# A ring of six state tiles in a selective scan, and its carry columns copied by ScalarE

### Which function is being tuned?

```python
x_dbl = jnp.einsum('bkdl,kcd->bkcl', xs, xproj_w)
dt, Bmat, Cmat = jnp.split(x_dbl, [R, R + N], axis=2)
delta = jax.nn.softplus(jnp.einsum('bkrl,kdr->bkdl', dt, dtproj_w) + dtproj_b[None, :, :, None])
A = -jnp.exp(A_logs)
def step(h, t):
    u_t, d_t, b_t, c_t = t
    h = jnp.exp(d_t[..., None] * A) * h + (d_t * u_t)[..., None] * b_t[:, :, None, :]
    return (h, jnp.einsum('bkdn,bkn->bkd', h, c_t))
_, ys = jax.lax.scan(step, h0, (tm(xs), tm(delta), tm(Bmat), tm(Cmat)))
```

### What was edited?

The h ring grows from four tiles to six; hc keeps four. To make room, four small operands share one tile `rows` at different partitions (which splits the load of `dtw` in two, so that six loads are counted instead of five), and delta is written into `ex` in place of a tile of its own; the Abs result goes to `low`, and the first softplus exponential waits until the delta in `ex` has been used and stored. The carry columns of each pair of steps are copied by ScalarE, behind the exponential of the odd step; VectorE waits for that copy before it takes the h slots again. GpSimd waits for one scan at a time, where it waited for both of a pair.

```diff
-HRING = 4
+HRING = 6
+CRING = 4
...
-        dt_rows = sb("dt_rows", [RK, CH])
-        dt_fold = sb("dt_fold", [2 * RK, MM])
-        dtw = sb("dtw", [2 * RK, 2 * P])
+        rows = sb("rows", [64 + 2 * RK, CH])
+        dt_rows = rows[0:RK, :]
+        b16 = rows[32:32 + NS, :]
+        dt_fold = rows[64:64 + 2 * RK, 0:MM]
+        dtw = sb("dtw", [64 + 2 * RK, 2 * P])
...
-        b16 = sb("b16", [NS, CH])
...
-        delta = sb("delta", [P, PACK])
...
-        hc = sb("hc", [P, HRING, CH])
+        hc = sb("hc", [P, CRING, CH])
...
-                    pe.wait_ge(prod_done, s + (1 + YLAG))
+                    pe.wait_ge(prod_done, s + (1 + HRING))
...
+                act.sem_inc(carried, HRING // 2)
...
-                    act.activation(ex[:, part], ps_x[:, :], ACT.Abs, bias=dtb[:, k // 2:k // 2 + 1]).then_inc(aux_drained, 1)
+                    act.activation(low[:, part], ps_x[:, :], ACT.Abs, bias=dtb[:, k // 2:k // 2 + 1]).then_inc(aux_drained, 1)
...
-                        act.activation(ex[:, :], ex[:, :], ACT.Exp, scale=-1.0).then_inc(soft_act, 1)
+                        if freed is not None:
+                            act.wait_ge(prep_step, freed[0])
+                            act.wait_ge(delta_stored, freed[1])
+                        act.activation(ex[:, :], low[:, :], ACT.Exp, scale=-1.0).then_inc(soft_act, 1)
...
+                        if i % 2 and c is not None:
+                            end = 0 if d else CH - 1
+                            k = (i - 1) % HRING
+                            act.activation(carry[:, ds(c * STEPS + (STEPS + i - 1), 2)],
+                                           h[:, k:k + 2, end:end + 1].rearrange("p a n -> p (a n)"), ACT.Copy).then_inc(carried, 1)
...
-                            soft_step(SOFT_AT.index(i), U * 8 + (AUX0 + 5), U + 3)
+                            soft_step(SOFT_AT.index(i), U * 8 + (AUX0 + 5), U + 3, (U * 4 + (PREP0 + 4), U * 48 + 144))
...
-                        dve.wait_ge(prod_done, s + (1 + YLAG - HRING))
+                        dve.wait_ge(prod_done, s + 1)
...
+                            if i % 2 == 0:
+                                dve.wait_ge(carried, U * (STEPS // 2) + (i // 2 + 1))
                             start = carry[:, ds(c * STEPS + i, 1)]
...
-                pool.sem_inc(prod_done, YLAG)
+                pool.sem_inc(prod_done, HRING)
...
-                    pool.tensor_tensor(delta[:, :], low[:, :], rl[:, :], ALU.add).then_inc(prep_step, 1)
+                    pool.tensor_tensor(ex[:, :], low[:, :], rl[:, :], ALU.add).then_inc(prep_step, 1)
...
-                        if i % 2 == 0:
-                            pool.wait_ge(scan_done, s + 2)
-                            if c is not None:
-                                end = 0 if d else CH - 1
-                                k = i % HRING
-                                pool.tensor_copy(carry[:, ds(c * STEPS + (STEPS + i), 2)],
-                                                 h[:, k:k + 2, end:end + 1].rearrange("p a n -> p (a n)"))
+                        pool.wait_ge(scan_done, s + 1)
...
-                        pool.wait_ge(ysum_done, s + (1 + YLAG + DG - HRING))
-                        pool.tensor_tensor(hc[:, i % HRING, :], h[:, i % HRING, :], crep[slot][:, :], ALU.mult).then_inc(prod_done, 1)
+                        pool.wait_ge(ysum_done, s + (1 + YLAG + DG - CRING))
+                        pool.tensor_tensor(hc[:, i % CRING, :], h[:, i % HRING, :], crep[slot][:, :], ALU.mult).then_inc(prod_done, 1)
```

More of the change, by code:

```diff
@@ L111, in scan_phase @@
         ysum_done = sem("ysum_done")
+        carried = sem("carried")
         y_evacuated = sem("y_evacuated")
@@ L144, in load_dt @@
                         sp.dma_start(dt_fold[k * RK:(k + 1) * RK, :], rows[:, ds(t0 + k * MM, MM)]).then_inc(dt_loaded, 16)
-                    sp.dma_start(dtw[:, :], dram["dtw"][ds(od, 1)].rearrange("a r n -> (a r) n")).then_inc(dt_loaded, 16)
+                    wts = dram["dtw"][ds(od, 1)].rearrange("a r n -> (a r) n")
+                    sp.dma_start(dtw[0:RK, 0:P], wts[0:RK, 0:P]).then_inc(dt_loaded, 16)
+                    sp.dma_start(dtw[64:64 + 2 * RK, P:2 * P], wts[:, P:2 * P]).then_inc(dt_loaded, 16)
                     sp.dma_start(dtb[:, :], dram["dtb"][ds(od, 1)].rearrange("a p n -> (a p) n")).then_inc(dt_loaded, 16)
@@ L174, in store_delta @@
                     rows = dram["delta"][i]
-                    sp.dma_start(rows[0:P, :], delta[:, 0:CH]).then_inc(delta_stored, 16)
+                    sp.dma_start(rows[0:P, :], ex[:, 0:CH]).then_inc(delta_stored, 16)
                     for k in range(2):
-                        sp.dma_start(rows[P:D, k * MM:(k + 1) * MM], delta[k * 64:(k + 1) * 64, CH:PACK]).then_inc(delta_stored, 16)
+                        sp.dma_start(rows[P:D, k * MM:(k + 1) * MM], ex[k * 64:(k + 1) * 64, CH:PACK]).then_inc(delta_stored, 16)
                 def load_drep(g, i):
@@ L231, in turn @@
                     store_y(*before)
-                    sp.wait_ge(prod_done, U * STEPS + (QSTEPS + YLAG))
+                    sp.wait_ge(prod_done, U * STEPS + (QSTEPS + HRING))
                     load_quarter(2, *now)
@@ L243, in turn @@
                     load_b16(second[1], second[2])
-                    sp.wait_ge(prod_done, U * STEPS + (2 * QSTEPS + YLAG))
+                    sp.wait_ge(prod_done, U * STEPS + (2 * QSTEPS + HRING))
                     load_quarter(3, *now)
@@ L247, in turn @@
                     store_delta(i)
-                    sp.wait_ge(prod_done, U * STEPS + (3 * QSTEPS + YLAG))
+                    sp.wait_ge(prod_done, U * STEPS + (3 * QSTEPS + HRING))
                     load_quarter(0, q, t0)
-                    sp.wait_ge(prod_done, U * STEPS + (4 * QSTEPS + YLAG))
+                    sp.wait_ge(prod_done, U * STEPS + (4 * QSTEPS + HRING))
                     load_quarter(1, q, t0)
@@ L284, in _ @@
                 sp.wait_ge(y_stored, 32 * (NU + 1) + 16)
-                sp.wait_ge(dt_loaded, 80 * (NU + 3))
+                sp.wait_ge(dt_loaded, 96 * (NU + 3))
                 sp.wait_ge(xc_loaded, 48 * (NU + 2))
@@ L310, in add_y @@
                     _, pair, g = place(i)
-                    pe.wait_ge(prod_done, s + (1 + YLAG))
+                    pe.wait_ge(prod_done, s + (1 + HRING))
                     for k in range(2):
-                        last = pe.matmul(ps_y[k * QD:(k + 1) * QD, g, :], sel[:, :], hc[:, i % HRING, k * MM:(k + 1) * MM],
+                        last = pe.matmul(ps_y[k * QD:(k + 1) * QD, g, :], sel[:, :], hc[:, i % CRING, k * MM:(k + 1) * MM],
                                          start=(pair == 0), stop=(pair == 2 * QUARTERS - 1), skip_group_check=True)
@@ L326, in step_product @@
                     else:
-                        last = pe.matmul(ps_x[:, :], dtw[:, P:2 * P], dt_fold[:, :], start=True, stop=True)
+                        last = pe.matmul(ps_x[:, :], dtw[64:64 + 2 * RK, P:2 * P], dt_fold[:, :], start=True, stop=True)
                     last.then_inc(aux_filled, 1)
@@ L331, in turn_b @@
                     for blk in range(NBLK):
-                        last = pe.transpose(ps_x[:, blk * NS:(blk + 1) * NS], b16[:, blk * P:(blk + 1) * P], ident[0:NS, 0:NS])
+                        last = pe.transpose(ps_x[:, blk * NS:(blk + 1) * NS], b16[:, blk * P:(blk + 1) * P], ident[32:32 + NS, 32:32 + NS])
                     last.then_inc(aux_filled, 1)
@@ L348, in _ @@
                     for k in range(2):
-                        last = pe.matmul(ps_y[k * QD:(k + 1) * QD, g, :], sel[:, :], hc[:, HRING - 1, 0:MM], start=True, stop=True)
+                        last = pe.matmul(ps_y[k * QD:(k + 1) * QD, g, :], sel[:, :], hc[:, CRING - 1, 0:MM], start=True, stop=True)
                     last.then_inc(ysum_done, 1)
-                pe.wait_ge(dt_loaded, 80)
+                pe.wait_ge(dt_loaded, 96)
                 for k in range(3):
@@ L365, in _ @@
                 for W in (1, 2):
-                    pe.wait_ge(dt_loaded, 80 * (W + 1))
+                    pe.wait_ge(dt_loaded, 96 * (W + 1))
                     for k in range(3):
@@ L398, in unit @@
                             if k == 0:
-                                pe.wait_ge(dt_loaded, U * 80 + 320)
+                                pe.wait_ge(dt_loaded, U * 96 + 384)
                             pe.wait_ge(aux_drained, U * 8 + (AUX0 + 5 + k))
@@ L425, in soft_in, with soft_step @@
                     act.activation(rl[:, part], ps_x[:, :], ACT.Relu, bias=dtb[:, k // 2:k // 2 + 1])
-                    act.activation(ex[:, part], ps_x[:, :], ACT.Abs, bias=dtb[:, k // 2:k // 2 + 1]).then_inc(aux_drained, 1)
-                def soft_step(k, at, W):
+                    act.activation(low[:, part], ps_x[:, :], ACT.Abs, bias=dtb[:, k // 2:k // 2 + 1]).then_inc(aux_drained, 1)
+                def soft_step(k, at, W, freed=None):
                     done = W * 5
@@ L472, in _ @@
```

(12 more changed lines are left out.)

### What did one profiled run look like?

The page is one execution under the profiler, slowest core; times in us unless marked ns, Lnnn a source line. Parts: engine busy times, 40 slices in busy tenths (PEclk is TensorE's granted clock), DMA queues, the critical chain, the costliest instruction groups (busy, mean ns, idle before and its releaser), DMA issues. The chain is left out here.

```text
span 9653.1 us, 121305 instructions
## 1 busy us (share of the span) xinstructions
PE 7564.1 (78%) x32268; PEld 3413.4 (35%) x32268; DVE 7952.5 (82%) x6373; ACT 6141.2 (64%) x10208; POOL 6033.1 (62%) x3246
## 2 busy tenths in 40 slices
PE   8996688788887888888888866589678887777777
PEld 2332344344443444444344432133234443222322
DVE  8896699999999999999999965576479998886555
ACT  2222788888888888888888863211288988112545
POOL 2222799999999999999999960000189999000000
PEclk9998899999999999999999987699889999887777
DMA  1323466565556656556556665301246666210000
GB/s 50 87 66 88 104 156 152 137 159 146 147 147 151 151 138 162 140 140 159 145 146 150 154 165 144 100 24 35 59 123 149 151 153 154 64 46 18 14 15 18
DMA packets 389630, 1087.46 MB, mean 113 GB/s; under 512 B 92696, under 2 KB 95412, under 8 KB 384514
## 3 DMA queue, kind: packets, MB, share of 16 engines
q1 hardware_dynamic: 379652, 1019.76, 42.4%
q0 software_dynamic: 6880, 52.35, 2.1%
q10 hardware_dynamic: 2688, 11.02, 0.4%
HBM read 857.33 MB, written 225.53 MB: 112 GB/s over the span
## 5 line engine op out<-in xcount | busy, mean ns | idle before, releaser
L617 POOL TENSOR_TENSOR scan_hc<-scan_h,scan_crep 128x1024 f32<-128x1024 f32 x1920 | 4513.0, 2374 | 81.7 <-PE scan_ps_y L313 65.2
L562 DVE TENSOR_TENSOR_SCAN scan_h<-scan_dA,scan_carry,scan_ps_b 128x1024 f32<-128x1024 f32 x1536 | 3535.9, 2336 | 341.4 <-PE scan_ps_b L305 94.6
L419 ACT ACTIVATE scan_dA<-scan_drep,scan_rates 128x1024 f32<-128x1024 f32 x1928 | 2206.6, 1145 | 728.6 <-DVE scan_h L562 719.8
L313 PE MATMUL scan_ps_y<-scan_hc,scan_sel 128*64 128x512 f32 x7712 | 2092.2, 621 | 2.5 <-POOL scan_hc L617 2.5
L460 ACT ACTIVATE scan_outer<-scan_duT,scan_bT 128x192 f32<-128x192 f32 x5168 | 1971.2, 442 | 0.1
L305 PE MATMUL scan_ps_b<-scan_ident,scan_duT 128*128 128x128 f32 x7696 | 1058.2, 281 | 764.3 <-DVE scan_h L562 764.3
L305 PEld LDWEIGHTS scan_ps_b<-scan_ident,scan_duT 128*128 128x128 f32 x7696 | 836.5, 142 | 1396.4 <-DVE scan_h L562 1350.2
L305 PE MATMUL scan_ps_b<-scan_ident,scan_outer 128*128 128x128 f32 x7696 | 1064.4, 282 | 242.7 <-DVE scan_h L562 145.4
L554 DVE TENSOR_TENSOR scan_ps_b<-scan_ps_b,scan_brep 128x1024 f32<-128x1024 f32 x960 | 1159.9, 1208 | 29.6 <-PE scan_ps_b L305 24.4
L305 PEld LDWEIGHTS scan_ps_b<-scan_ident,scan_outer 128*128 128x128 f32 x7696 | 835.1, 142 | 956.4 <-DVE scan_h L562 543.3
L562 DVE TENSOR_TENSOR_SCAN scan_h<-scan_dA,scan_ps_b 128x1024 f32<-128x1024 f32 x384 | 861.1, 2276 | 127.9 <-PE scan_ps_b L305 92.0
(11 more groups left out here) (210 smaller groups left out, 8319.4 us busy)
## 6 DMA issues: line engine op xcount, KB each, us to landing
scan_crep<-scratch_c SPq DMA_DIRECT2D x1296, 256.0 KB, 5.0
scan_brep<-scratch_b SPq DMA_DIRECT2D x648, 256.0 KB, 6.1
scan_drep<-scratch_delta SPq DMA_DIRECT2D x492, 256.0 KB, 8.5
scratch_y<-scan_ysb SPq DMA_DIRECT2D x164, 384.0 KB, 4.5
scan_xu<-scratch_xc SPq DMA_DIRECT2D x84, 512.0 KB, 7.3
scratch_delta<-scan_delta SPq DMA_DIRECT2D x84, 512.0 KB, 7.3
scan_yfwd<-scratch_y SPq DMA_DIRECT2D x80, 384.0 KB, 7.8
scan_xu<-scratch_xc SPq DMA_DIRECT2D x168, 128.0 KB, 8.8
```

Of the source, the lines that this page charges most:

```text
L313: last = pe.matmul(ps_y[k * QD:(k + 1) * QD, g, :], sel[:, :], hc[:, i % HRING, k * MM:(k + 1) * MM], start=(pair == 0), stop=(pair == 2 * ...
L419: act.activation(dA[:, i % ARING, :], drep[parity][g][:, :], ACT.Exp, scale=rates[parity][:, col:col + 1]).then_inc(exp_done, 1)
L562: dve.tensor_tensor_scan(h[:, i % HRING, step], dA[:, i % ARING, step], ps_b[:, i % 2, step], start, ALU.mult, ALU.add).then_inc(scan_done, 1)
L617: pool.tensor_tensor(hc[:, i % HRING, :], h[:, i % HRING, :], crep[slot][:, :], ALU.mult).then_inc(prod_done, 1)
```

### What were the times without the change?

| | |
|---|---|
| median of 3 runs (lowest, highest) | 9671.5 us (9667.2, 9677.83) |
| profiled execution, its span | 9654.61 us, 9653.1 us |
| busy share of the span | DVE 82%, PE 78%, ACT 64%, POOL 62% |
| scans of the long phase (L562, with carry) | 1536, mean 2336 ns |
| scans of the short phase (L562, no carry) | 384, mean 2276 ns |
| products h x C on GpSimd (L617) | 1920, mean 2374 ns |

### What did the forecast say?

GpSimd and VectorE, nearly full in the long scan phase, were taken as the bound. Savings of 72 us (GpSimd's waits), at most about 10 (short phase) and 15 (TensorE), about 97, gave 9,575 us, range 9,515 to 9,640.

### What happened to the run time?

New time over old: 0.9977, so close to no change.

The changed kernel takes 9648.6 us (median of 10, 9618.2 to 9654.4) against 9665.6 us for the kernel before (median of 10, 9655.6 to 9682.5). The ratio is 0.9977, 95% interval 0.9967 to 0.9987: about 17 us faster, where 97 us were forecast.

A forecast was written before the change was run, and what follows sets the result against it.

The forecast's parts named there:

- the sum: Both scan phases: 72 us from GpSimd, at most about 10 in the short phase, 15 from TensorE; about 97 us.
- GpSimd's hold: Long scan phase: VectorE's 46 us of waits for GpSimd's product in 3,000 us vanish, 72 us over 1,536 scans.
- TensorE's part: VectorE's waits before scans for TensorE's sums, 36 us in 3,000, shrink as steps come more evenly: 15 us.
- That six slots take up GpSimd's preparation: Long phase: with six h slots, GpSimd's 3.46 us preparation operations, four per 24 steps, fit the lag the ring allows.
- ScalarE's copies: Long phase: one copy per two steps, about 0.2 us each, some 100 us in 3,000; ScalarE stays under VectorE.
- The named way to a slower kernel: ScalarE lags while draining transposes, delaying TensorE's fills: 0.05 us more a scan, 9,700 us; slower given 0.08.
- The short phase: 384 scans without carry copies: VectorE waits 32 us for GpSimd, itself nearly full; at most about 10 us come back.

### Why was the prediction wrong?

**What failed.** The forecast was 9,575 us (9,515 to 9,640), and the kernel took 9,648.6. The step that failed is the sum: it took the waits that the change removes as time gained, and had no term for VectorE's wait for its loads, which it put at nothing without a reason. The main cause of the small gain is that VectorE, no longer held back by GpSimd, runs into the loads of the B tiles that it multiplies by. That wait was 0.5 us in 3,000 us of the kernel before and 44.9 in the changed one. Over the 1,536 scans of the long phase (992 in those 3,000 us) that makes an estimated 70 us, as much as the 72 us that the end of GpSimd's hold was to bring. With only the two B tiles of each unit's second half requested as soon as VectorE had used the old ones ("early B loads" below), the changed kernel took 9522.5 us, 126 us less, and the wait was gone. The same early B loads in the kernel before brought 15 us, and in its long phase GpSimd's hold stayed (47.0 us in 3,000).

**Why B came late.** A unit is 24 steps of the scan; the units that go through a sequence backwards also load the result of the forward ones. In such a reverse unit about 7 MB of loads and stores go out one behind the other, in one train that begins with the store of y and keeps the DMA engines full, and the B tile for step 19 stands at its end. Over 21 reverse units the train moved 241 GB/s on average in the kernel before and 239 in the changed one, so the change did not slow it. In the kernel before the tile landed 32.1 us after the train's start and VectorE wanted it after 33.0: a margin of 0.9 us, which shows as no more than 0.5 us of waiting in 3,000. In the changed kernel it landed after 32.7 us and was wanted after 31.2: VectorE had become 1.8 us quicker to this step and the train had not. Of the 44.9 us, 35.6 are such waits for step 19's tile; the rest are waits for that of step 13, in units of both directions. With 0.74 MB of forward rows left out of the train, the tile landed after 29.3 us, the wait fell to 6.4 us in 3,000 and the kernel took 9537 us, though the requests waited for the same events as in the changed kernel. Forward units have no such rows; there the gain came in full, 72.3 to 70.5 us a unit, while the reverse ones went from 73.6 to 74.8. The Trainium skill, page "DMA: Bandwidth & Descriptors", section "Rules for kernel authors", says to issue a DMA early and wait for it late, so that its fixed setup cost overlaps with computing. The trace agrees with the advice, by the 126 us; what the earlier issue avoided here was the train ahead of the tile.

**GpSimd's hold (forecast: 46 us of waits vanish, 72 over the long phase).** Right: 46.0 became 1.1 us. With the B loads out of the way the change was worth more than the 97 us of the sum: 126 us between the kernel before and the changed one, both with early B loads.

**TensorE's part (forecast: 15 us less, as steps come more evenly).** Too small, once B was in time. Between those same two kernels VectorE's waits for TensorE fell from 42.2 to 13.6 us in 3,000, an estimated 45 us over the long phase by the count of scans, where GpSimd's hold gave 71. In the change as it was made 33.7 us were left.

**That six slots take up GpSimd's preparation.** Not needed, and in the changed kernel hardly used: of 991 products in 3,000 us one ended after the scan four steps on had begun, which is when a fifth slot is needed. With ScalarE's copies and four slots the hold stayed away too (2.5 us), and with early B loads four slots took 9528 us and six 9522, the same within the noise. The change as it was made took 9648.6 us with six slots and 9622.0 with four, where B was waited for 29.6 us in 3,000 instead of 44.9; why B was less late with four is open. And six slots with the copies left on GpSimd took 9537 us with early B loads: either relief is enough.

**ScalarE's copies (forecast: 0.2 us each, about 100 us in 3,000, without harm).** Right: 189 ns, 93.5 us. VectorE waited 7.4 us for them. The named way to a slower kernel, ScalarE falling behind, did not come; the way that came was not named. Nor does the time given for that way follow from its price: 0.05 us more for each of 1,536 scans is 77 us, which would make about 9,750 us and not 9,700.

**The short phase (forecast: at most 10 us).** In the profiled executions it went from 1175 to 1172 us, from its first scan to its last. There too B was waited for, 15.0 us in 800 against 3.2 before. With early B loads it took 1163 us without the change and 1152 with it, 11 us less, near the forecast.

### What carries over to other kernels?

A load without a wait in the profile is not a load with slack: before an engine is made faster, look at how long before its use each of its tiles lands, and at what stands ahead of it in the queue. Where loads are requested when a consumer has freed the space, tie each request to the engine that reads the tile, and put first what is needed first. When two reliefs of one hold are planned, try each alone: here either was enough, and beside the moved copies the deeper ring brought nothing that was measured.

### What did the runs show of the hardware?

A wait of VectorE was followed by slower TensorE work. Matmuls of the changed kernel about a wait for B that ended at 3122.76 us (start us, us):

```profile
3119.67 1.09 PE L309 MATMUL scan_ps_b<-scan_ident,scan_outer 128*128 128x128 f32 x8
...
3126.53 1.97 PE L309 MATMUL scan_ps_b<-scan_ident,scan_duT 128*128 128x128 f32 x8 [3.71 <-DVE scan_h L577]
3128.43 1.98 PE L317 MATMUL scan_ps_y<-scan_hc,scan_sel 128*64 128x512 f32 x4
```

The windows view gives the granted clock of that stretch (third column from the end):

```profile
3126.00:3132.00 6.00, 5.47 (x22) 3.25 (x24) 5.86 (x4) 5.16 (x10) 3.87 (x2) 0.58 0.84 197
```

TensorE stood still for 3.71 us, and then eight transposes took 1.97 us instead of 1.09 and four sums 1.98 instead of 1.08, at a granted clock of 0.58 of full: mostly the lower of its two levels, 1.2 GHz instead of 2.4. GpSimd's products then waited for the sums (2.13 us), and VectorE for a fill some 13 us after the wait for B (1.89 us, until 3136.46). Just ahead of that fill TensorE also summed the forward rows, for 2.84 us, so the lower clock is not shown to be the only reason. The Trainium skill, page "TensorE: Matmul & The Clock Gate", section "Part 1: The HAM clock gate", describes a drop from 2.4 to 1.2 GHz after idle time; the trace agrees, by 1.97 against 1.09 us. What this echo costs was not measured by itself; TensorE's part of VectorE's waits was 33.7 us in 3,000 with late B tiles and 13.6 with early ones.

One train of loads and stores does not run like the next. From the issue of y's store until the last B tile had landed, the 21 reverse units moved 234 to 261 GB/s in the kernel before (241 on average) and 221 to 262 in the changed one (239). Why single trains are slower is open; it was not tried. A margin that is an average can so be missing in one unit and large in the next: 2 of the 21 tiles came late before the change, 19 of 21 after it.
